# Attention over a sorted edge list: passes over the edges in rounds of a third of a batch, with a fifth kv buffer

## The chip, the cores and the metric

One NeuronCore of one Trainium2 chip runs the whole program. The metric is the device time of one execution in microseconds (us). The kernel before took 3732.03 us, the median of three runs.

## The reference, cut to what matters

A graph of 6250 nodes and 106,250 edges, which come sorted by destination, goes through two layers of attention along its edges; a mixture of 8 experts over the nodes follows. Only the attention is touched here. Per layer:

```python
q, k, v = (x @ W.T + b for each of q, k, v)          # 4 heads of 16 channels
logits = (q[dst] * k[src]).sum(-1) / 4
m = segment_max(logits, dst)
e = exp(logits - m[dst])
denom = segment_sum(e, dst)
out = segment_sum(v[src] * (e / denom[dst])[..., None], dst) + x @ Ws.T + bs
```

## The kernel before, in words

The program has five stages: a setup (projections and tables of indices), an edge pass for layer 0, a node stage, an edge pass for layer 1, and the experts. The change is in `edge_phase`, which runs once per layer and is one program with five instruction streams that meet by semaphores alone. Nothing reorders it: each engine does what its own Python loop writes, in that order.

The edges stand in slots of 128, all with destinations in one tile of 128 nodes. A pass has 880 slots, in 44 **batches** of 20. A batch falls into three **thirds** of 7, 7 and 6 slots (`SUBS`). Batch `b` goes through these steps:

- **GpSimd (POOL)**, L656 to L664: for each slot one indirect DMA reads the k and v rows of 128 source nodes into `kv[b % KV]`. Before it reuses a buffer it waits until the batch that had it is weighed (`weighted`).
- **VectorE (DVE)**: `make_to_edge` (L754) compares the slot's places with the partition number, which gives a 0/1 matrix `to_edge`. On **TensorE (PE)** `spread_q` (L670) multiplies it with q, so that each edge has its q in `psQ`. `logits` (L762) waits for both `psQ` and the gathered k, multiplies them into `kq`, and sums over channels.
- PE turns the logits of a batch (`turn_logits`). On DVE `segments` (L774) takes running maxima, PE spreads their ends (`spread_ends`, into `psS`), and `maxima` (L788) joins them across slots into `top` and writes `gap`. **ScalarE (ACT)** takes the exponentials, PE turns them back, ACT copies them to `weight`.
- The maximum can grow from batch to batch: `limits` and `factors` (DVE), `growth` (ACT) and `spread_factor` (PE) give the factor with which `rescale` (L816) corrects the running sum.
- Per third: `make_to_node` (L825, a 0/1 matrix the other way), `weigh` (L835, v times weight into `wv`), on ACT `put_weights`, on PE `sum_slots` (L710, into `psP`), and on DVE `add` (L843), a chain of one addition per slot that carries the running sum from slot to slot in `run[b % 2]`.
- **SyncE (SP)**, L632 to L653: loads `places` and `mask` of a batch (`load`) and stores `run` of a finished batch to memory (`store`), in one queue. The first addition of batch `b` waits until the store of batch `b - 2` has landed, since it writes the same half of `run` (L846).

The order around the change: DVE, PE and ACT each loop over `i`, and in pass `i` work on three batches at once: batch `i` is new (`to_edge`, `spread_q`, `logits`), batch `i - 1` is in the middle (`segments`, `maxima`), batch `i - 2` is old (`make_to_node`, `weigh`, `sum_slots`, `add`). The loops are at L722 (PE), L858 (DVE) and L929 (ACT). In this order DVE's `maxima` comes a few instructions after `segments` of the same pass, with PE's `spread_ends` in between.

In layer 0, ACT and DVE also split 24 blocks of expert weights into a high and a low part beside the pass (`w_top`, `w_rest`, L898 to L902 and L940 to L949).

Of the kernel before, what the change touches and what calls it, by code (L numbers as in the profile page):

```python
# [16 lines left out]
P = 128  # L17
N, E, D = 6250, 106250, 256
HEADS, CH = 4, 16
HC = HEADS * CH  # L20
# [13 lines left out]
BATCH = 20  # L34
# [43 lines left out]
def build(nc, d):  # L78
# [10 lines left out]
    with ExitStack() as whole:  # L89
# [451 lines left out]
        def edge_sem(name):  # L541
            return whole.enter_context(nc.semaphore(name))

        KV = 4
        kv_in = [[edge_sem(f"kv_in{i}_{j}") for j in range(NSUB)] for i in range(KV)]
        places_in = [edge_sem(f"places_in{i}") for i in range(2)]
        mask_in = [edge_sem(f"mask_in{i}") for i in range(2)]
# [14 lines left out]
        def load_sums(eng, regs, g, layer):  # L562
            tiles = range(GROUP * g, GROUP * (g + 1))
            eng.reg_load(regs, end_at[0:1, tiles.start:tiles.stop])  # L564
            for t, r in zip(tiles, regs):
                end = eng.snap(r, min_val=0, max_val=SLOTS)
                eng.dma_start(acc[:, t, :], run_t[bass.ds(end, 1)].rearrange("o p c -> (o p) c")).then_inc(end_loads[g], 16)  # L567


        def edge_phase(layer):  # L570
            with ExitStack() as phase:
                def sb(name, shape, dt=F32):
                    return phase.enter_context(nc.sbuf_tensor(f"{name}_{layer}", shape, dt))
# [51 lines left out]
                splits = layer == 0  # L625
                begin, end = BATCHES * layer, BATCHES * (layer + 1)

                def slots_of(b):
                    return slice(BATCH * (b - begin), BATCH * (b - begin + 1))

                @block.sync
                def _(sp):  # L632
                    def load(b):
                        wait_past(sp, to_edge_made, NSUB * (b - 1))
                        sp.dma_start(places[:, b % 2, :], rel_t[slots_of(b)].rearrange("s e -> (s e)").partition_broadcast(P))\
                            .then_inc(places_in[b % 2], 16)
                        if b >= 2:
                            sp.wait_ge(chain, link(b - 2, "top"))
                        for h in range(HEADS):
                            sp.dma_start(mask[BATCH * h:BATCH * (h + 1), b % 2, :], mask_t[slots_of(b)])\  # L640
                                .then_inc(mask_in[b % 2], 16)

                    def store(b):
                        sp.wait_ge(added, BATCH * (b + 1))
                        sp.dma_start(run_t[slots_of(b)].rearrange("s p c -> p s c"), run[:, b % 2, :, :]).then_inc(sums_out[b % 2], 16)

                    for b in range(begin, end + 3):
                        if b < end:
                            load(b)
                        if b - 3 >= begin:  # L650
                            store(b - 3)
                    for i in range(2):
                        sp.wait_ge(sums_out[i], 16 * (end // 2))  # L653

# [11 lines left out]
                @block.tensor  # L666
                def _(pe):
                    regs = [pe.alloc_register(f"q_at_{layer}_{s}") for s in range(BATCH)]

                    def spread_q(b, j, at):  # L670
                        n = NSUB * b + j
                        pe.wait_ge(to_edge_made, n + 1)
                        wait_past(pe, kq_made, n - 1)
                        pe.sem_inc(passed_pe, 1)
# [47 lines left out]
                    for i in range(begin, end + 2):  # L722
                        new, mid, old = i < end, begin < i <= end, i - 2 >= begin
                        if new:
                            pe.reg_load(regs, q_at[0:1, slots_of(i)])
                            at = [pe.snap(r, min_val=0, max_val=(NT - 1) * HC) for r in regs]
                        if mid:
                            turn_logits(i - 1)
                        if new:
                            spread_q(i, 0, at)  # L730
                        if old:
                            if i - 2 > begin:
                                spread_factor(i - 2)
                            sum_slots(i - 2, 0)
                        if mid:
                            spread_ends(i - 1)
                        if new:
                            spread_q(i, 1, at)
                        if mid:
                            spread_change(i - 1)  # L740
                            turn_ex(i - 1)
                        if old:
                            sum_slots(i - 2, 1)
                        if new:
                            spread_q(i, 2, at)
                        if old:
                            sum_slots(i - 2, 2)

                @block.vector
                def _(dve):  # L750
# [107 lines left out]
                    for i in range(begin, end + 2):  # L858
                        new, mid, old = i < end, begin < i <= end, i - 2 >= begin
                        if new:  # L860
                            make_to_edge(i, 0)
                        if old:
                            make_to_node(i - 2, 0)
                            weigh(i - 2, 0)
                        if mid:
                            segments(i - 1)
                        if new:
                            make_to_edge(i, 1)
                        if old:
                            make_to_node(i - 2, 1)  # L870
                        if mid:
                            maxima(i - 1)
                        if old:
                            weigh(i - 2, 1)
                        if mid:
                            limits(i - 1)
                        if new:
                            logits(i, 0)
                        if old:
                            if i - 2 > begin:  # L880
                                rescale(i - 2)
                            add(i - 2, 0)
                        if mid:
                            factors(i - 1)
                        if new:
                            make_to_edge(i, 2)
                        if old:
                            make_to_node(i - 2, 2)
                            weigh(i - 2, 2)
                        if new:  # L890
                            logits(i, 1)
                        if old:
                            add(i - 2, 1)
                        if new:
                            logits(i, 2)
                        if old:
                            add(i - 2, 2)
                        if splits and mid and i <= n_parts:  # L898
                            dve.wait_ge(w_topped, i)
                            if i >= 2:  # L900
                                dve.wait_ge(w_out, 32 * (i - 1))
                            dve.tensor_tensor(w_rest[:, :], w_raw[:, :], w_top[:, :].bitcast(F32), ALU.subtract).then_inc(w_rested, 1)  # L902

                @block.scalar
                def _(act):
# [23 lines left out]
                    for i in range(begin, end + 2):  # L929
                        mid, old = begin < i <= end, i - 2 >= begin  # L930
                        if old:
                            put_weights(i - 2, 0)
                            put_weights(i - 2, 1)
                        if mid:
                            exponentials(i - 1)
                            take_ex(i - 1)
                            growth(i - 1)
                        if old:
                            put_weights(i - 2, 2)
                        if splits and mid and i <= n_parts:  # L940
# [3 lines left out]
                        if splits and i < n_parts:  # L944
                            if i >= 1:
                                act.dma_start(w_raw[:, :], d["expert_w"][i]).then_inc(w_in, 16)
                            act.wait_ge(w_in, 16 * (i + 1))
                            wait_past(act, w_out, 32 * i)
                            act.activation(w_top[:, :], w_raw[:, :], ACT.Copy).then_inc(w_topped, 1)  # L949
# [706 lines left out]
```

## Time and profile before

| | before |
|---|---|
| median of three runs | 3732.03 us (3731.3 to 3739.07) |
| profiled execution, its own time | 3728.42 us |
| its span, first to last instruction | 3726.4 us |
| first and last gather of layer 0's pass start at | 129.1 us, 1325.9 us |
| first and last gather of layer 1's pass start at | 1448.4 us, 2635.6 us |
| last addition of layer 1's pass | 2671.3 us |

The profiled execution's own time is 2.0 us above its span (what lies around the first and the last instruction) and 3.6 us below the median. Layer 1's pass holds nothing but the steps above; layer 0's also has the splitting of weights. The expert stage starts at about 2677 us and isn't touched.

### The profile page before, as it was taken

To read this page: it belongs to the slowest core of one execution; us is meant where nothing else is said; L and a number is where in the kernel's file an instruction comes from. 1 tells how busy PE (TensorE), PEld (TensorE's weight loads), DVE (VectorE), ACT (ScalarE), POOL (GpSimd) and SP (SyncE) were. 2 spreads that over 40 slices of the span, in tenths; PEclk is the share of its full clock that TensorE was granted. 3 is DMA by queue.
4 is the path that set the end of the run, shared out by engine and by line. 5 is a ranking of instruction groups with operands and counts; after the bars stand their busy time and mean duration, and the time that the engine had idled before them with its cause. 6 is when DMAs were issued, how large, how long until landed. Compare 5 with 4: busy or idle time off the path is not lost. (4 is left out here: it accounts for less than half of the span.)

```text
span 3726.4 us, 53970 instructions
## 1 busy us (share of the span) xinstructions
PE 2608.8 (70%) x15561; PEld 2307.9 (62%) x15561; DVE 2206.7 (59%) x5968; ACT 796.1 (21%) x1665; POOL 1907.3 (51%) x1832
## 2 busy tenths in 40 slices
PE   6355665558766656566665666666459999999999
PEld 4245555547655544455555555555349889889898
DVE  6455666557766653566666666666435555555565
ACT  0000000000000001000000000000036666666665
POOL 2577777777777725777777777777200000000000
PEclk8555555555555555555555555555569999999999
DMA  5344444454444432354444444444420000000000
GB/s 174 104 120 121 120 120 122 124 136 115 110 97 108 96 66 83 80 110 95 104 101 99 107 96 110 95 110 95 125 96 1 21 21 1 21 21 1 21 11 11
DMA packets 370325, 313.79 MB, mean 84 GB/s; under 512 B 277755, under 2 KB 311443, under 8 KB 370048
## 3 DMA queue, kind: packets, MB, share of 16 engines
q1 hardware_dynamic: 289264, 159.56, 17.7%
q0 software_dynamic: 58432, 122.90, 13.0%
q10 hardware_dynamic: 22352, 27.74, 2.8%
q8 instruction: 162, 2.65, 0.3%
q14 instruction: 115, 0.94, 0.1%
HBM read 222.38 MB, written 87.67 MB: 83 GB/s over the span
## 5 line engine op out<-in xcount | busy, mean ns | idle before, releaser
L662 POOL DMA_INDIRECT kv<-kv_table,ix_all x1760 | 1848.3, 1050 | 547.4 <-issue 536.2
L718 PE MATMUL psP<-wv,to_node 128*128 128x68 f32 x3520 | 815.6, 424 | 175.5 <-ACT wv L918 172.5
L718 PEld LDWEIGHTS psP<-wv,to_node 128*128 128x128 f32 x3520 | 770.4, 330 | 201.0 <-issue 187.4
L677 PE MATMUL psQ<-q_sb,to_edge 128*128 x5280 | 584.5, 235 | 338.6 <-DVE to_edge L758 335.8
L677 PEld LDWEIGHTS psQ<-q_sb,to_edge 128*128 128x128 bf16 x5280 | 474.6, 114 | 465.7 <-issue 387.8
L855 DVE SCALAR_TENSOR_TENSOR run<-run,keep_all,psP 128x68 f32<-128x68 f32 x1672 | 474.9, 284 | 56.8 <-PE psP L718 3.3
L1528 DVE TENSOR_TENSOR hid_lo_x<-full_x,hid_hi_x 128x448 fp32r<-128x448 f32 x448 | 277.7, 623 | 293.9 <-ACT hid_hi_x L1409 289.5
L1212 POOL DMA_DIRECT2D x_x<-in_x x7 | 6.6, 948 | 841.1 <-DVE total_x L1572 799.6
L1409 ACT ACTIVATE full_x<-psH_x,offset_x,scale_x 128x448 f32<-128x448 f32 x448 | 332.4, 742 | 326.8 <-PE psH_x L1263 326.6
L766 DVE TENSOR_TENSOR kq<-kv,psQ 128x448 f32<-128x448 f32 (+1 forms) x264 | 156.3, 592 | 392.2 <-DMA kv<-kv_table,ix_all 391.0
L1409 ACT ACTIVATE hid_hi_x<-psH_x,offset_x,scale_x 128x448 fp32r<-128x448 f32 x448 | 332.7, 743 | 0.0
L686 PE MATMUL psL<-identity,logit 128*80 128x128 f32 x88 | 38.3, 435 | 374.1 <-DVE logit L770 373.7
L790 DVE CUSTOM_DVE_ANT_0 junk<-psS,joins 80x21 f32<-80x21 f32 x88 | 15.6, 177 | 441.2 <-PE psS L690 441.2
L831 DVE TENSOR_TENSOR to_node<-columns,rel_all 128x896 f32<-128x896 f32 (+1 forms) x264 | 273.0, 1034 | 0.0
L909 ACT ACTIVATE ex<-gap 80x128 f32<-80x128 f32 x88 | 27.2, 309 | 1149.5 <-DVE gap L803 1149.5
L686 PEld LDWEIGHTS psL<-identity,logit 128*80 128x80 f32 x88 | 12.5, 142 | 391.0 <-DVE logit L770 391.0
L1261 PE MATMUL psO_x<-w_hi_x,hid_hi_x 128*128 128x256 f32 x784 | 223.8, 286 | 11.7 <-DVE hid_lo_x L1528 11.7
L1572 DVE SCALAR_TENSOR_TENSOR total_x<-psO_x,gate_x,total_x 128x256 f32<-128x256 f32 x343 | 161.8, 482 | 99.5 <-PE psO_x L1263 95.4
L1263 PE MATMUL psO_x<-w_hi_x,hid_lo_x 128*128 128x256 f32 x784 | 220.3, 281 | 0.0
L1262 PE MATMUL psO_x<-w_lo_x,hid_hi_x 128*128 128x256 f32 x784 | 220.1, 281 | 0.0
L918 ACT ACTIVATE wv<-weight 128x28 f32<-128x28 f32 (+1 forms) x264 | 61.2, 241 | 593.9 <-PE psP L718 581.4
L1261 PE MATMUL psH_x<-y_hi_x,w_hi_x 128*128 128x448 f32 x448 | 170.9, 381 | 13.9 <-issue 12.5
(258 smaller groups left out, 3755.4 us busy)
## 6 DMA issues: line engine op xcount, KB each, us to landing
run_table<-run SPq DMA_DIRECT2D x88, 680.0 KB, 7.4
places<-place_table SPq DMA_DIRECT2D x88, 640.0 KB
kv<-kv_table,ix_all POOLq DMA_INDIRECT x1760, 2.6
xT<-in_xT ACTq DMA_DIRECT2D x7, 896.0 KB, 6.8
x_sb<-in_x SPq DMA_DIRECT2D x7, 896.0 KB, 5.6
x_x<-in_x POOLq DMA_DIRECT2D x7, 896.0 KB, 5.8
out<-total_x SPq DMA_DIRECT2D x7, 896.0 KB, 4.6
w_raw<-in_expert_w ACTq DMA_DIRECT2D x24, 256.0 KB, 9.4
```

Source lines behind the costliest of these rows:

```text
L662: pool.indirect_dma_start(kv[:, b % KV, s, :], None, kv_t, bass.IndirectOffsetOnAxis(ix_all[:, slots_of(b).start + s:slots_of(b).start + s ...
L677: ins = pe.matmul(psQ[n % 2][:, ts(i, HC)], to_edge[:, n % 2, i, :], q_sb[:, k, :, :].rearrange("p i c -> p (i c)")[:, bass.ds(at[s], HC)] ...
L718: ins = pe.matmul(psP[n % 2][:, ts(i, OUT)], to_node[:, n % 2, i, :], wv[:, n % 2, i, :, :].rearrange("p h c -> p (h c)"), start=True, sto ...
L766: dve.tensor_tensor(kq[:, n % 2, 0:many * HC].rearrange("p (s c) -> p s c", c=HC), kv[:, b % KV, of, 0:HC], psQ[n % 2][:, 0:many * HC].rea ...
L831: dve.tensor_tensor(to_node[:, n % 2, 0:many, :], columns[:, :].unsqueeze(1).to_broadcast([P, many, P]), rel_all[:, at:at + many].unsqueez ...
L855: ins = dve.scalar_tensor_tensor(to, so_far, keep_all[:, first + s:first + s + 1], part, ALU.mult, ALU.add)
L1261: pe.matmul(out, a_hi, b_hi, start=first, stop=False)
L1262: pe.matmul(out, a_hi, b_lo, start=False, stop=False)
L1263: return pe.matmul(out, a_lo, b_hi, start=False, stop=last)
L1409: act.activation(to, psH[n % len(psH)][:, 0:HTOK], ACT.Relu, bias=offset[:, layer, at:at + 1], scale=scale[:, layer, at:at + 1]).then_inc( ...
L1528: dve.tensor_tensor(hid_lo[layer][:, m, of], full[:, n % 4, :], hid_hi[layer][:, m, of].bitcast(F32), ALU.subtract).then_inc(parted, 1)
L1572: dve.scalar_tensor_tensor(total[:, u, :], psO[n % len(psO)][:, 0:D], gate[:, u, e:e + 1], so_far[:, u, :], ALU.mult, ALU.add).then_inc(ad ...
```

## The change

The loops now run over rounds `n`, one per third of a batch. In round `n` each step works on the third that lies a fixed number of rounds behind: `make_to_edge` and `spread_q` on third `n + 1`, `logits` on third `n`, `make_to_node`, `weigh`, `put_weights` and `sum_slots` on third `n - 7`, `add` on third `n - 8`. `segments` of batch `i - 1` stands in the second round of batch `i`, `maxima` in the third, `limits`, `growth` and `factors` in the first two rounds after. `kv` has five buffers. To make room, `run` of layer 0 lies in `skip`, which isn't in use then. SP stores batch `b - 5` instead of `b - 3` behind the loads of batch `b`.

```diff
-        KV = 4
+        KV = 5
...
+        TO_WEIGH, TO_ADD = 7, 8
+        STORE_LAG = 5
...
-                run = sb("run", [P, 2, BATCH, OUT])
+                if layer == 0:
+
+                    run = skip[:, :, :].rearrange("p i c -> p (i c)")[:, 0:2 * BATCH * OUT].rearrange("p (u s c) -> p u s c", u=2, c=OUT)
+                else:
+                    run = sb("run", [P, 2, BATCH, OUT])
...
+                rounds = range(NSUB * begin, NSUB * end + TO_ADD)
+
+
+                def behind(n, lag):
+                    return divmod(n - lag, NSUB) if NSUB * begin <= n - lag < NSUB * end else None
...
-                    for b in range(begin, end + 3):
+                    for b in range(begin, end + STORE_LAG):
                         if b < end:
                             load(b)
-                        if b - 3 >= begin:
-                            store(b - 3)
+                        if b - STORE_LAG >= begin:
+                            store(b - STORE_LAG)
...
+                    spread_q(begin, 0)
+                    for n in rounds:
+                        i, third = divmod(n, NSUB)
+                        if third == 0 and ongoing(i - 1):
                             turn_logits(i - 1)
...
+                        if behind(n, -1):
+                            spread_q(*behind(n, -1))
+                        if third == 1 and ongoing(i - 1):
                             spread_ends(i - 1)
...
+                        if behind(n, TO_WEIGH):
+                            sum_slots(*behind(n, TO_WEIGH))
...
+                    make_to_edge(begin, 0)
+                    for n in rounds:
+                        i, third = divmod(n, NSUB)
+                        if behind(n, -1):
+                            make_to_edge(*behind(n, -1))
+                        if third == 0 and ongoing(i - 2):
+                            limits(i - 2)
+                        if third == 1 and ongoing(i - 2):
+                            factors(i - 2)
+                        if third == 1 and ongoing(i - 1):
                             segments(i - 1)
...
+                        if third == 2 and ongoing(i - 1):
                             maxima(i - 1)
...
+                        if behind(n, TO_WEIGH):
+                            make_to_node(*behind(n, TO_WEIGH))
+                            weigh(*behind(n, TO_WEIGH))
+                        if behind(n, 0):
+                            logits(*behind(n, 0))
+                        if behind(n, TO_ADD):
+                            b, j = behind(n, TO_ADD)
+                            if j == 0 and b > begin:
+                                rescale(b)
+                            add(b, j)
```

The first place is on DVE, where `segments` and `maxima` of a batch stand among the matrices of the thirds (layer 1). Before:

```order
L758 TENSOR_SCALAR to_edge<-places,place 128x896 [waits q_spread,places_in0]
L831 TENSOR_TENSOR to_node<-columns,rel_all 128x896 [waits summed]
L840 TENSOR_TENSOR wv<-kv,weight 128x28x16 [waits summed,ex_taken]
L777 SCALAR_TENSOR_TENSOR up<-mask,psL 80x128 [waits mask_in1,turned]
L780 SCALAR_TENSOR_TENSOR seg<-mask,up 80x128 [waits chain]
L783 TENSOR_TENSOR ends<-own_slot,seg 80x20 [waits chain]
L785 TENSOR_TENSOR ends<-own_slot,seg 80x20
L758 TENSOR_SCALAR to_edge<-places,place 128x896 [waits q_spread,places_in0]
L831 TENSOR_TENSOR to_node<-columns,rel_all 128x896 [waits summed]
L790 ISA junk,into<-psS,joins 80x21 [waits ends_spread]
```

Now, from the second round of a batch on:

```order
L769 TENSOR_SCALAR to_edge<-places,place 128x768 [waits q_spread,places_in0]
L824 SCALAR_TENSOR_TENSOR factor<-grown,follows 1x4 [waits grown_made]
L788 SCALAR_TENSOR_TENSOR up<-mask,psL 80x128 [waits mask_in0,turned]
L791 SCALAR_TENSOR_TENSOR seg<-mask,up 80x128 [waits chain]
L794 TENSOR_TENSOR ends<-own_slot,seg 80x20 [waits chain]
L796 TENSOR_TENSOR ends<-own_slot,seg 80x20
L842 TENSOR_TENSOR to_node<-columns,rel_all 128x896 [waits summed]
L851 TENSOR_TENSOR wv<-kv,weight 128x28x16 [waits summed,ex_taken]
L777 TENSOR_TENSOR kq<-kv,psQ_1 128x448 [waits kv_in3_1,q_spread]
```

In this round `segments` has come between `to_edge` and `to_node`, `weigh` follows each `to_node`, and the instruction that needs `ends_spread` has left the neighbourhood of `segments`.

The second place, also on DVE, is from `top` (which lets SP go on) to the first addition of a batch (which needs SP's store, `sums_out`). Before:

```order
L799 SCALAR_TENSOR_TENSOR top<-mask,outof,merged 80x128
L803 TENSOR_TENSOR gap<-psL,top 80x128 [waits ex_made,chain]
L804 SCALAR_TENSOR_TENSOR change<-top,own_slot,ends 80x1
L840 TENSOR_TENSOR wv<-kv,weight 128x28x16 [waits summed,ex_taken]
L809 TENSOR_SCALAR limit<-psS 1x4 [waits change_spread]
L766 TENSOR_TENSOR kq<-kv,psQ_1 128x448 [waits kv_in2_0,q_spread]
L770 TENSOR_REDUCE logit<-kq 128x7x4 [waits turned,kq_made]
L820 SCALAR_TENSOR_TENSOR carry<-psF,run 128x68 [waits added,factor_spread]
L855 SCALAR_TENSOR_TENSOR run<-carry,keep_all,psP_1 128x68 [waits sums_out0,added,summed,carried]
```

Now:

```order
L810 SCALAR_TENSOR_TENSOR top<-mask,outof,merged 80x128
L814 TENSOR_TENSOR gap<-psL,top 80x128 [waits ex_made,chain]
L815 SCALAR_TENSOR_TENSOR change<-top,own_slot,ends 80x1
L842 TENSOR_TENSOR to_node<-columns,rel_all 128x896 [waits summed]
L851 TENSOR_TENSOR wv<-kv,weight 128x28x16 [waits summed,ex_taken]
L777 TENSOR_TENSOR kq<-kv,psQ_1 128x384 [waits kv_in3_2,q_spread]
L781 TENSOR_REDUCE logit<-kq 128x6x4 [waits turned,kq_made]
L831 SCALAR_TENSOR_TENSOR carry<-psF,run 128x68 [waits added,factor_spread]
L866 SCALAR_TENSOR_TENSOR run<-carry,keep_all,psP_1 128x68 [waits sums_out0,added,summed,carried]
```

The rows between are much the same. What moved is the batch: before, `top` is of batch `i - 1` and the addition of batch `i - 2`; now they are still of `i - 1` and `i - 2`, but the store that the addition waits for (batch `i - 4`) has gone to stand in SP's queue behind the masks of batch `i + 1`, which wait for just this `top`. Before, it stood behind the masks of batch `i - 1`, which wait for `top` of batch `i - 3`.

## Rows read from the trace of the kernel before

**Rows 1.** The page: the span, and busy time of each engine.

```profile
span 3726.4 us, 53970 instructions
PE 2608.8 (70%) x15561; PEld 2307.9 (62%) x15561; DVE 2206.7 (59%) x5968; ACT 796.1 (21%) x1665; POOL 1907.3 (51%) x1832
```

**Rows 2.** 1490 to 2608 us: the gathers (ns min/median/max), POOL's idle time, busy us by engine.

```profile
L662 POOL DMA_INDIRECT kv<-kv_table,ix_all x827: 947/952/2528, 1490.3 to 2607.9; - x166
POOL kv L662 <- issue: 252.0, 827, 0.3
1490.00:2608.00 1118.00, 709.94 (x4426) 618.52 (x4426) 708.29 (x2086) 57.01 (x246) 866.02 (x827) 0.50 0.44 100
```

**Rows 3.** All gathers: page group; POOL's waits for DVE; busy us by engine (PE, PEld, DVE, ACT, POOL).

```profile
L662 POOL DMA_INDIRECT kv<-kv_table,ix_all x1760 | 1848.3, 1050 | 547.4 <-issue 536.2
POOL kv L662 <- DVE wv L840: 2.7, 3, 2.0
129.10:1326.90 1197.80, 744.64 (x4660) 646.82 (x4660) 740.85 (x2190) 70.80 (x282) 928.05 (x880) 0.50 0.46 115
1448.40:2636.60 1188.20, 744.01 (x4660) 646.71 (x4660) 735.20 (x2166) 59.44 (x257) 920.26 (x880) 0.50 0.44 100
```

**Rows 4.** Timeline, layer 1, two bursts of matrices (start us, us, engine, line).

```profile
1803.57 1.07 DVE L831 TENSOR_TENSOR to_node<-columns,rel_all 128x896 f32<-128x896 f32 x1
1803.74 1.74 POOL L662 DMA_INDIRECT kv<-kv_table,ix_all  x1 [0.30 <-issue]
1804.57 0.61 DVE L840 TENSOR_TENSOR wv<-kv,weight 128x448 f32<-128x448 f32 x1
...
1806.18 0.44 DVE L758 TENSOR_SCALAR to_edge<-places,place 128x896 bf16<-128x896 bf16 x1
1806.55 1.08 DVE L831 TENSOR_TENSOR to_node<-columns,rel_all 128x896 f32<-128x896 f32 x1
...
1807.05 1.40 POOL L662 DMA_INDIRECT kv<-kv_table,ix_all  x1 [0.30 <-issue]
```

**Rows 5.** Timeline, layer 0, the burst of a third of six slots.

```profile
1316.78 0.40 DVE L758 TENSOR_SCALAR to_edge<-places,place 128x768 bf16<-128x768 bf16 x1
1316.81 2.54 POOL L662 DMA_INDIRECT kv<-kv_table,ix_all  x1 [0.30 <-issue]
1317.10 0.94 DVE L831 TENSOR_TENSOR to_node<-columns,rel_all 128x768 f32<-128x768 f32 x1
...
1317.97 0.54 DVE L840 TENSOR_TENSOR wv<-kv,weight 128x384 f32<-128x384 f32 x1
```

**Rows 6.** Waits, 1490 to 2608 us (us in total, times, longest us).

```profile
DVE kq L766 <- DMA kv<-kv_table,ix_all: 246.9, 95, 7.0
...
DVE junk L790 <- PE psS L690: 127.8, 41, 3.3
```

**Rows 7.** Timeline around one `top`; then all stores of `run`, issue and landing.

```profile
1811.38 0.34 DVE L799 SCALAR_TENSOR_TENSOR top<-mask,outof,merged 80x128 f32<-80x128 bf16 x1
1811.74 2.20 SPq L640 DMA_DIRECT2D mask<-mask_table  x4
...
1812.08 0.61 DVE L840 TENSOR_TENSOR wv<-kv,weight 128x448 f32<-128x448 f32 x1
...
1812.70 0.62 DVE L766 TENSOR_TENSOR kq<-kv,psQ 128x448 f32<-128x448 f32 x1
...
L645 SPq DMA_DIRECT2D run_table<-run x88: 372/406/410, 210.9 to 2671.3; - x88
...
DMA to landing us min/median/max: 5.6/7.4/8.6
```

**Rows 8.** Every `to_node` of both passes (ns min/median/max).

```profile
L831 DVE TENSOR_TENSOR to_node<-columns,rel_all x264: 937/1079/1089, 183.0 to 2665.1; 128x896 f32<-128x896 f32 x88, 128x768 f32<-128x768 f32 x44
```

**Rows 9.** End of layer 1's pass: busy us from the last `kq` on; the last additions.

```profile
2639.22:2671.32 32.10, 20.50 (x90) 19.10 (x90) 25.56 (x77) 1.64 (x7) 0.00 (x0) 0.50 0.20 44
...
2669.43 1.89 DVE L855 SCALAR_TENSOR_TENSOR run<-run,keep_all,psP 128x68 f32<-128x68 f32 x6 [0.82 <-PE psP L718]
```

More of the change, by code:

```diff
@@ L626, in edge_phase, with ongoing @@
                 begin, end = BATCHES * layer, BATCHES * (layer + 1)
+                rounds = range(NSUB * begin, NSUB * end + TO_ADD)
+                def behind(n, lag):
+                    return divmod(n - lag, NSUB) if NSUB * begin <= n - lag < NSUB * end else None
+                def ongoing(b):
+                    return begin <= b < end
                 def slots_of(b):
@@ L668, in _, with spread_q @@
                     regs = [pe.alloc_register(f"q_at_{layer}_{s}") for s in range(BATCH)]
-                    def spread_q(b, j, at):
+                    at = []
+                    def spread_q(b, j):
                         n = NSUB * b + j
+                        if j == 0:
+                            pe.reg_load(regs, q_at[0:1, slots_of(b)])
+                            at[:] = [pe.snap(r, min_val=0, max_val=(NT - 1) * HC) for r in regs]
                         pe.wait_ge(to_edge_made, n + 1)
@@ L720, in sum_slots @@
                         ins.then_inc(summed, 1)
[L722 to L727, printed above, removed]
-                            turn_logits(i - 1)
[L729 to L735, printed above, removed]
+                    spread_q(begin, 0)
+                    for n in rounds:
+                        i, third = divmod(n, NSUB)
+                        if third == 0 and ongoing(i - 1):
+                            turn_logits(i - 1)
+                        if behind(n, -1):
+                            spread_q(*behind(n, -1))
+                        if third == 1 and ongoing(i - 1):
                             spread_ends(i - 1)
-                        if new:
-                            spread_q(i, 1, at)
-                        if mid:
+                        if third == 1 and ongoing(i - 2) and i - 2 > begin:
+                            spread_factor(i - 2)
+                        if third == 2 and ongoing(i - 1):
                             spread_change(i - 1)
                             turn_ex(i - 1)
[L742 to L747, printed above, removed]
+                        if behind(n, TO_WEIGH):
+                            sum_slots(*behind(n, TO_WEIGH))
                 @block.vector
@@ L856, in add @@
                             ins.then_inc(added, 1)
[L858 to L865, printed above, removed]
-                            segments(i - 1)
[L867 to L871, printed above, removed]
-                            maxima(i - 1)
[L873 to L901, printed above, removed]
@@ new lines, in _ @@
+                    make_to_edge(begin, 0)
[8 more added lines that the diff above has]
+                        if third == 1 and ongoing(i - 1):
+                            segments(i - 1)
+                        if third == 2 and ongoing(i - 1):
+                            maxima(i - 1)
+                        if behind(n, TO_WEIGH):
[8 more added lines that the diff above has]
+                            add(b, j)
+                        if splits and third == 2 and i < n_parts:
+                            dve.wait_ge(w_topped, i + 1)
+                            if i >= 1:
+                                dve.wait_ge(w_out, 32 * i)
@@ L928, in _ @@
                         act.dma_start(w_raw[:, :], d["expert_w"][0]).then_inc(w_in, 16)
[L929 to L934, printed above, removed]
+                    for n in rounds:
+                        i, third = divmod(n, NSUB)
+                        if behind(n, TO_WEIGH):
+                            put_weights(*behind(n, TO_WEIGH))
+                        if third == 0 and ongoing(i - 2):
+                            growth(i - 2)
+                        if third == 2 and ongoing(i - 1):
                             exponentials(i - 1)
                             take_ex(i - 1)
[L937 to L940, printed above, removed]
+                        if splits and third == 0 and 1 <= i <= n_parts:
                             act.wait_ge(w_rested, i)
@@ L943, in _ @@
                             act.dma_start(w_lo_t[i - 1], w_rest[:, :].bitcast(F32)).then_inc(w_out, 16)
-                        if splits and i < n_parts:
-                            if i >= 1:
+                            if i < n_parts:
                                 act.dma_start(w_raw[:, :], d["expert_w"][i]).then_inc(w_in, 16)
+                        if splits and third == 1 and i < n_parts:
                             act.wait_ge(w_in, 16 * (i + 1))
```

## The prediction, on record before the changed kernel ran

> **What bounds the kernel now.** I read the busy times first: no engine is busy for more than 70% of the span [rows 1], so the answer lies in the stages. The chain of waits that ended last can't help, as it only covers the stage after the edge passes; so I took the two edge passes by windows, and in them the waits of each engine. In a steady stretch of layer 1 POOL's busy time (866.0 us) and its gaps of about 0.3 us between two gathers (252.0 us) add up to the whole stretch, 1118.0 us [rows 2]. POOL waits for nothing there, and over both passes it waited for a free kv buffer three times, 2.7 us in all [rows 3]. DVE is the other way round: 17.1 us busy per batch (708.29 us over 827 gathers, 20 to a batch, so 41.35 batches [rows 2]), 6.0 us waiting for gathers and 3.1 us waiting for PE's `psS` [rows 6], of a batch time of 27.0 us. So both passes last as long as POOL needs to issue 880 gathers, plus the end in which the last batches are worked off. The rounds and the fifth buffer are aimed at waits that cost nothing now.
>
> What then can change? A gather takes 0.952 us in the median but 1.05 in the mean [rows 2, 3]. The excess is 1848.3 - 1760 x 0.952 = 173 us over both passes, 1.96 us per batch. It comes from DVE. The gather at 1803.74 falls into `to_node` and ends at 1805.48, 0.84 us after that `to_node` ends (1804.64); that at 1807.05 ends at 1808.45, 0.82 us after its `to_node` [rows 4]. So a gather that starts while such a matrix is being made stands still until its end and then needs 0.83 us more, that is 0.95 less the 0.12 that have passed: I count a hold from the gather's start to the end of the DVE operation, less 0.13. In the first case `weigh` was already running and the gather got in between; in the burst of a six-slot third the gather at 1316.81, just behind the start of `to_edge`, was held through `to_edge`, `to_node` and `weigh`, and ended at 1319.35, 0.84 us after `weigh` [rows 5]. An operation that starts during a gather does not matter to it: the gather between the two ran from 1805.78 (0.30 after 1805.48) to 1806.75 (0.30 before 1807.05), 0.97 us, though `to_edge` began at 1806.18 [rows 4]. The change moves just these operations, so here is where it can gain or lose.
>
> **The change part by part.**
>
> 1. *Fifth buffer:* removes at most the 2.7 us [rows 3]; POOL is already ahead. I take 0.
>
> 2. *`psS` wait, 3.1 us per batch of DVE:* goes, since `maxima` stands a round after `segments`. DVE then reaches the next gather earlier and waits longer for it: worth 0 while POOL sets the pace. The same holds for PE's and ACT's waits. The cover is POOL's pace; without it DVE would need 17.1 us and its remaining waits per batch.
>
> 3. *Holds.* With 0.952 + 0.305 = 1.257 us from one gather to the next, a lone operation of length d holds a gather for (d - 0.13)^2 / (2 x 1.257) on average, if it falls anywhere. Lengths: `to_edge` 0.44 (0.40 for six slots), `to_node` 1.08 (0.94), `weigh` 0.61 (0.54) [rows 4, 5]; one follows another some 0.08 before its end. As a rule for the borders I take what these rows show: after a seven-slot `to_node` the gather gets in, through `to_edge` into `to_node`, and through a six-slot `to_node` into `weigh`, it doesn't.
> Before, per batch: two bursts `to_edge`, `to_node` of seven slots: a start in `to_edge` (chance 0.31/1.257 = 0.25) is held 1.16 us, a start in `to_node` (0.71) 0.5 us: 0.65 each. The lone `weigh`: 0.09. The six-slot burst: 0.21 x 1.46 + 0.64 x 0.87 + 0.04 = 0.91. The small operations `seg`, `merged` and `top` with two tensors: about 0.07. Sum 2.37; measured 1.96, so the recipe gives 1.2 times too much, and I scale by 0.83.
> After: in the second and third round `to_edge` stands alone in front of `segments` or `maxima` (0.03 to 0.04), then `to_node` and `weigh` of seven slots: 0.76 x 0.475 + 0.24 x 0.38 = 0.45. With the small ones 0.51 and 0.53. In the first round `to_edge`, `limits`, `to_node`, `weigh` of six slots: 0.25 x 1.55 + 0.64 x 0.88 = 0.95. Sum 1.99, scaled 1.65. That is 0.31 us less per batch, over 88 batches **-27 us**.
> The borders are the weak point. If a gather got in at each, the same sums give 1.37 after (-52 us against 1.96); if at none, 2.89 (+82 us). Scaled to what they give for before (1.29 and 3.04), these two would be +11 and -9. I take the rule seen in the rows, and keep the two unscaled figures as ends.
>
> 4. *The store.* `add` of a batch waits for the store of the batch two before. Before, that store was issued a whole batch earlier. Now SP issues it behind four mask loads that wait for the `top` which DVE writes in the same round. The nearest rows: masks 2.20 us of issue after `top`, then a store that lands 7.4 us (5.6 to 8.6) after its issue [rows 7]. That is 9.7 us from `top` to the addition. DVE has in between `gap`, `change` (0.4), `to_node` (1.0), `weigh` (0.5), `kq` and its sum (1.1) and `carry` (0.2): 3.2 us. So DVE stands still for 6.5 us per batch, where the diff promises no such wait; behind it queue seven additions, the next `to_edge` and `to_node`, and so PE's `spread_q` and `sum_slots`. DVE's batch becomes 17.1 + 6.5 + some 0.3 of gaps = 23.9 us, against POOL's 1.257 x 20 + 1.65 = 26.8 us. It stays hidden, with 2.9 us to spare: I take 0. The cover goes at a landing of about 10.3 us; each us beyond costs 88 us. Between 5.6 and 8.6 it is 0.
>
> 5. *The ends of the passes.* From the last `kq` to the last addition DVE takes 32.1 us, of which it is busy 25.6 [rows 9]. Now it has one third more to weigh there (0.87 + 0.46) and two more to add (14 x 0.31, [rows 9], and `carry`): 5.9 us more. The waits (6.5 us) mostly go, as each step needs only what was handed over a round ago: 31.5 to 34.5 us. I take +1.5 us per pass, **+3 us**; bounds -1 and +5.
>
> The setup, the node stage and the experts are not touched: 0.
>
> The Trainium skill (SBUF — State Buffer, section "SBUF: two separate sides") says that the ports VectorE and GpSimd share are locked for a whole instruction by whichever starts first, and that "the other fully blocks". Taken literally DVE would be held by gathers as well. Yet 264 `to_node` took 937 to 1089 ns, the spread between six and seven slots alone [rows 8]: no gather held one. By that rule each of some nine matrix operations would lose about 0.75 x 0.48 us, DVE's batch would reach 27 us and the wait for the store would show. The measurement decides, and I give it no weight beyond rival B.
>
> Sum: -27 + 3 = -24 us against the profiled execution's own 3728.4 us: 3704.4. The median of the runs stands 3.6 us above that execution, so I expect a median of **3708 us**, 0.6% less.
>
> **The rivals.**
>
> A. *The holds come to the same.* DVE's bursts start at a fixed distance behind a landing gather, so they don't fall anywhere: they may hit the same gathers as before. For it: the scaled variants (+11, -9) lie around nothing. Against it: `to_edge` loses its neighbour in two rounds of three. Time: +3 us from the ends, 3735 us, within 7.5 us of no change.
>
> B. *Slower: the store becomes the bound.* The place is the first addition of each batch, the price 88 us per us of landing beyond 10.3 us. For it: the store now goes out right behind four mask loads and in front of `places`, and in layer 0 beside the weight blocks. Against it: no store of 88 landed later than 8.6 us [rows 7]. With 11 us of landing it is +62 us, and the holds lessen in part: about 3780 us.
>
> C. *Slower: a gather gets in at no border,* as `weigh` now always stands behind `to_node`. 2.89 us per batch: +82 + 3, 3817 us. Against it: it would have given 3.04 before, where 1.96 was measured.
>
> D. *The bursts fall between the starts.* Nearly no holds: below -60 us, under 3668 us.
>
> **How the numbers follow.** The forecast (holds fall by 0.1 to 0.7 us per batch, 3668 to 3724 us) gets 0.52, A 0.24, B 0.14, C 0.08, D 0.02. 0.2% (7.5 us) is about what a measurement of this kernel can tell from no change. Faster: forecast and D, 0.54; same: A, 0.24; slower: B and C, 0.22. The range goes from the forecast's low end, 3668 us, over A to 3765 us, which takes in the near third of B; D, C and the rest of B stay outside, some 0.19.
>
> **What would show it.** Right, step by step: the gaps of 0.3 us and 27 us per batch stay POOL's, so that POOL's busy time and its gaps fill a window of either pass; mean gather 1.03 us in place of 1.05; `psS` leaves DVE's waits, and a wait of the first addition (`run<-carry`) of some 6 us per batch for `run_table<-run` takes its place; DVE still waits for gathers once or twice per batch; 32 to 35 us from the last `kq` to the last addition. Wrong: POOL waiting for `weighted` (B), DVE never waiting for gathers (B), a mean gather of 1.05 (A) or over 1.08 (C).

## The result, and the profile after

The changed kernel took 3841.08 us, the median of eight runs (3833.3 to 3846.93); before took 3730.27 us in eight runs beside them. The ratio is 1.0292, 95% interval 1.0277 to 1.0307: slower by 2.9%. The profiled execution took 3840.62 us. The page of after, against [rows 1]:

```profile
span 3838.6 us, 53970 instructions
PE 2684.4 (70%) x15561; PEld 2374.2 (62%) x15561; DVE 2207.1 (57%) x5968; ACT 802.4 (21%) x1665; POOL 2013.9 (52%) x1832
```

DVE has the same work (2206.7 us before), POOL has 106.6 us more. The gathers on the page, the waits from 1490 to 2608 us (total, times, longest), and both passes by windows (columns as in [rows 3]):

```profile
L679 POOL DMA_INDIRECT kv<-kv_table,ix_all x1760 | 1955.4, 1111 | 545.6 <-issue 537.1
```

```profile
DVE kq L777 <- DMA kv<-kv_table,ix_all: 414.1, 82, 7.6
...
POOL kv L679 <- issue: 240.0, 784, 1.4
...
DVE run L866 <- DMA run_table<-run: 14.1, 5, 4.5
```

```profile
128.40:1374.40 1246.00, 778.20 (x4644) 676.62 (x4644) 740.43 (x2171) 77.59 (x279) 976.86 (x880) 0.50 0.45 111
1499.00:2746.40 1247.40, 778.73 (x4642) 676.60 (x4643) 725.61 (x2147) 58.85 (x254) 978.53 (x880) 0.50 0.40 95
```

POOL's gathers and the 0.3 us gaps between them still fill both passes, and POOL waits for no buffer. The same 1760 gathers take 1955.4 us in place of 1848.3 [rows 3]: +107.1 of the 112.2 us by which the span grew; the ends of the passes make 6.6 (below). DVE waits longer for gathers than before [rows 6]. Above 1760 x 0.952 = 1675.5 us the holds come to 279.9 us, 3.18 us per batch, where before had 1.96. In the timeline of layer 1, a six-slot and a seven-slot burst:

```profile
1870.45 0.94 DVE L842 TENSOR_TENSOR to_node<-columns,rel_all 128x768 f32<-128x768 f32 x1
...
1871.24 1.45 POOL L679 DMA_INDIRECT kv<-kv_table,ix_all  x1 [0.31 <-issue]
1871.32 0.54 DVE L851 TENSOR_TENSOR wv<-kv,weight 128x384 f32<-128x384 f32 x1
...
1876.55 1.08 DVE L842 TENSOR_TENSOR to_node<-columns,rel_all 128x896 f32<-128x896 f32 x1
1876.76 2.23 POOL L679 DMA_INDIRECT kv<-kv_table,ix_all  x1 [0.30 <-issue]
1877.56 0.61 DVE L851 TENSOR_TENSOR wv<-kv,weight 128x448 f32<-128x448 f32 x1
```

The gather at 1876.76 ends at 1878.99, 0.82 us after `weigh` (1878.17): it was held through `to_node` and `weigh` alike. I took all bursts of the trace apart in this way, by the gathers that had started ahead of `weigh` and were still running 0.06 us after `to_node` had ended. One that ends some 0.83 us after `to_node` "got in"; one that ends some 0.83 us after `weigh` was "held through". None of 225 got in ahead of `weigh`; before, 76 of 76 did in the burst in front of `segments` [rows 4], and 12 of 68 in the six-slot one [rows 5]. And the starts don't fall anywhere: of the 167 in seven-slot bursts 160 lie within 0.25 us behind the start of `to_node`, where a start inside it is held longest.

### The profile page after: what moved, and what is told of

Same layout as the page of the kernel before. It is cut to its first block and busy times, and to the rows that moved or that the text cites. A ratio compares the mean times of both kernels' runs of the same rounds, so it can differ in the third digit from the quotient of the medians.

```text
span 3838.6 us, 53970 instructions
## 1 busy us (share of the span) xinstructions
PE 2684.4 (70%) x15561; PEld 2374.2 (62%) x15561; DVE 2207.1 (57%) x5968; ACT 802.4 (21%) x1665; POOL 2013.9 (52%) x1832
## 5 line engine op out<-in xcount | busy, mean ns | idle before, releaser
L679 POOL DMA_INDIRECT kv<-kv_table,ix_all x1760 | 1955.4, 1111 | 545.6 <-issue 537.1
L698 PE MATMUL psQ<-q_sb,to_edge 128*128 x5280 | 686.4, 233 | 601.3 <-DVE to_edge L769 597.6
L698 PEld LDWEIGHTS psQ<-q_sb,to_edge 128*128 128x128 bf16 x5280 | 548.6, 108 | 763.9 <-issue 654.3
L866 DVE SCALAR_TENSOR_TENSOR skip<-skip,keep_all,psP 128x68 f32<-128x68 f32 x836 | 237.4, 284 | 27.6 <-PE psP L739 0.8
L866 DVE SCALAR_TENSOR_TENSOR run<-run,keep_all,psP 128x68 f32<-128x68 f32 x836 | 237.4, 284 | 27.6 <-PE psP L739 0.8
L907 ACT ACTIVATE grown<-limit 1x4 f32<-1x4 f32 x88 | 18.0, 204 | 821.9 <-DVE limit L820 821.9
```

The source lines that it names most:

```text
L679: pool.indirect_dma_start(kv[:, b % KV, s, :], None, kv_t, bass.IndirectOffsetOnAxis(ix_all[:, slots_of(b).start + s:slots_of(b).start + s ...
L698: ins = pe.matmul(psQ[n % 2][:, ts(i, HC)], to_edge[:, n % 2, i, :], q_sb[:, k, :, :].rearrange("p i c -> p (i c)")[:, bass.ds(at[s], HC)] ...
```

## The experiments

Theory: the holds are the whole loss. Rivals: the store, the fifth buffer, DVE's order. All ratios are to before on the same chip, with 95% intervals. Before itself took 3721 to 3750 us (medians) on the chips used, so sums taken from the traces of two chips are rough by some 20 us; the ratios are not.

**Holds taken away (e1, e2, e7).** e1 gives `to_node` and `weigh` one operand in PSUM in place of SBUF (PE copies `columns` there once per pass; the turned `ex` is read in place, in two halves, with the waits that this needs). e2 is the same edit of the kernel before. e7 has the edit in the changed kernel, but `weigh` still reads its weights from SBUF, so that only `columns` moves.

```diff
-    dve.tensor_tensor(to_node[...], columns[:, :].unsqueeze(1)...
+    dve.tensor_tensor(to_node[...], psX[:, P:2 * P].unsqueeze(1)...
...
-    weights = weight[:, b % 2, :]...
+    weights = turned_ex(b)...
```

> Holds theory: the 112 us are gathers held by DVE operations with two tensors in SBUF. Here to_node reads columns, and weigh the weights, from PSUM, so neither has two; to_edge and the small operations of segments and maxima are left (0.1 to 0.4 us of hold per batch). Mean gather 0.96 to 0.98 us, and 3841 less 88 x (3.2 less 0.3), 3570 to 3610 us. Rival (the rounds themselves, with the store that the first addition waits for): the holds don't matter, it stays over 3800 us; or, with the holds gone, DVE becomes the bound and it ends at 3620 to 3720 us, some 100 us above its twin made from the kernel before.

> The same edit to the kernel before, with one more wait of DVE for the turned exponentials. Holds theory: mean gather 0.96 to 0.98 us, 3730 less 88 x (1.96 less 0.3), 3565 to 3605 us, within 15 us of its twin made from the changed kernel, so that the whole difference of 112 us goes. Rival (rounds): some 100 us or more below the twin.

> The changed kernel with only the columns of to_node in PSUM; weigh keeps its two tensors in SBUF. Holds theory: to_node no longer holds; a gather that starts just behind its start runs on, and the next meets at most the last 0.15 us of weigh: 0.2 to 0.5 us of hold per batch, ratio 0.955 to 0.97. If weigh alone makes the holds: no change, ratio 1.03.

Measured: e1 3575.8 us, 0.954 (0.9524 to 0.9555); e2 3658.7 us, 0.9762 (0.9745 to 0.9779); e7 3605.77 us, 0.9672 (0.9651 to 0.9692). e7 came as expected, e1 nearly so. e2 did not: its expectation, 3565 to 3605 us against the 3730 of before, is a ratio of 0.956 to 0.966, and it was not level with e1. The gathers of e1 on its page, one of them in its timeline, and two of DVE's waits over the whole span:

```profile
L683 POOL DMA_INDIRECT kv<-kv_table,ix_all x1760 | 1686.0, 958 | 545.9 <-issue 537.2
```

```profile
1709.57 0.94 DVE L851 TENSOR_TENSOR to_node<-psX,rel_all 128x768 f32<-128x768 f32 x1
1710.38 0.95 POOL L683 DMA_INDIRECT kv<-kv_table,ix_all  x1 [0.30 <-issue]
1710.43 0.53 DVE L860 TENSOR_TENSOR wv<-kv,psX 128x384 f32<-128x384 f32 x1
```

```profile
DVE run L875 <- DMA run_table<-run: 144.4, 39, 5.1
DVE skip L875 <- DMA run_table<-skip: 141.8, 38, 4.8
```

A gather that starts in `to_node` now takes 0.95 us, and the operations are no shorter: the 269.4 us that POOL saves against after are holds. Of these `columns` alone brings 239.2 (1716.2 us of gathers in e7). The rows of e2, of its page and of POOL's and DVE's waits:

```profile
L666 POOL DMA_INDIRECT kv<-kv_table,ix_all x1760 | 1695.7, 963 | 625.2 <-issue 532.3
```

```profile
POOL kv L666 <- DVE wv L849: 84.5, 17, 7.3
```

```profile
DVE junk L796 <- PE psS L695: 451.5, 87, 12.6
```

With the holds gone POOL waits for buffers in the old order, behind a DVE that waits for `psS`; the rounds remove that and are then worth 82.9 us (3658.7 to 3575.8). Nearly all of it lies in layer 0, where ACT and DVE also split weights: 1.364 us from gather to gather in e2 and 1.265 in e1, against 1.264 and 1.261 in layer 1. In e2's layer 0 (129 to 1330 us) DVE waits 319.2 us for `psS`, and PE, which makes it, 186.0 us for ACT's part of `wv`; that the splitting makes ACT late is likely, but no run takes it away. So what the change aims at is real, but was hidden by slow gathers. e1 beats both kernels.

**Buffers and store (e8 to e12).** Edits of one number: `STORE_LAG` 4 (e9) and `KV` 4 (e10) in the kernel of e1, the same two in the changed kernel (e11, e12). e8 is the kernel before with `KV` 5 and, to make room, `run` of layer 0 in `skip`.

```diff
-        KV = 5
+        KV = 4
...
-        STORE_LAG = 5
+        STORE_LAG = 4
```

> The kernel before with the fifth kv buffer alone (run of layer 0 in skip). Holds theory: POOL waited 2.7 us for a buffer in all, so no change, ratio 0.997 to 1.003. Rival (the fifth buffer, or where tensors lie, causes the loss): ratio over 1.01.

> The kernel of e1 with the store of batch b - 4 (before: b - 5) behind the loads of batch b, so that it is issued a batch earlier and the first addition no longer waits for it. Theory (POOL's issue is the bound and DVE's wait for the store, some 3.7 us a batch in e1, is hidden): the time stays that of e1, ratio to before 0.947 to 0.960; only DVE's waits move, from run_table<-run to kv. Rival (the store wait is on the path once the holds are gone): 40 us or more faster, ratio below 0.944.

> The kernel of e1 with four kv buffers. Theory (POOL never waits for a buffer as the weighing comes 7 rounds behind, 2 1/3 batches, and four buffers hold): ratio to before 0.947 to 0.962, POOL waits for weigh less than 10 us. Rival (with the holds gone POOL is far enough ahead that the fifth buffer is needed): ratio above 0.97 and a wait of POOL for wv.

> The changed kernel with the store of batch b - 4 behind the loads of batch b. It takes a hidden wait off DVE and adds no work. Theory (a burst of matrices stands at a fixed distance behind the gather DVE last waited for; the store wait lies behind that in only a few batches): ratio to before 1.02 to 1.04, gathers 1.10 to 1.12 us. Rival (the store wait is what puts the bursts on the gathers' starts): ratio below 1.01. Rival (the store wait itself is the loss): ratio below 1.01 with the gathers as long as in the changed kernel.

> The changed kernel with four kv buffers. Theory (the fifth buffer does nothing, as in e8): ratio to before 1.02 to 1.04, POOL waits for weigh less than 10 us. Rival (the fifth buffer lets POOL run ahead and moves the bursts): ratio outside 1.015 to 1.045.

Measured: e8 0.9996 (0.9983 to 1.0009), e9 0.9558 (0.9537 to 0.958), e10 0.9549 (0.9533 to 0.9565), e11 1.027 (1.0244 to 1.0295), e12 1.0282 (1.0265 to 1.0299). None differs from its parent (the kernel that it edits) beyond the intervals. The fifth buffer does nothing in any of the three kernels, and the store's wait is hidden, in e1 as well, where it is 286 us long.

**Position (e3 to e6).** e3: the kernel before, with `weigh` of the second third right behind its `to_node`. e4: the changed kernel with `weigh` behind `to_edge`, ahead of the small operations. e5 and e6: the changed kernel with two and four useless operations of some 0.23 us ahead of each seven-slot `to_node`.

```diff
 e3:
     make_to_node(i - 2, 1)
+    weigh(i - 2, 1)
     maxima(i - 1)
-    weigh(i - 2, 1)
 e4:
     make_to_edge(*behind(n, -1))
+    weigh(*behind(n, TO_WEIGH))
     limits, factors, segments, maxima
     make_to_node(*behind(n, TO_WEIGH))
-    weigh(*behind(n, TO_WEIGH))
 e5 (e6: range(4)):
+    if third >= 1 and ongoing(i - 1):
+        for turn in range(2):
+            dve.tensor_tensor(idle[...], psL[0:LANES, 0:P], seg[:, :], ALU.subtract)
     if behind(n, TO_WEIGH):
         make_to_node(*behind(n, TO_WEIGH))
```

> The kernel before with one thing of the change alone: the weigh of the second third stands right behind its to_node instead of behind maxima. Holds theory: if a gather isn't let in between to_node and weigh, 0.4 to 0.6 us more hold per batch, 3765 to 3785 us; if it is let in, as in the first burst of the kernel before, 3725 to 3735 us. Rival (rounds): no change, 3730 us.

> The changed kernel with weigh moved from behind to_node to behind to_edge, so that segments and maxima part it from to_node in two rounds of three. Holds theory: runs of 1.6 us fall to 1.08 and about 1.0 us, holds by 0.4 to 1.2 us per batch, 3735 to 3805 us. Rival (rounds): no change, 3841 us.

> The changed kernel with two useless DVE operations (80x128, one tensor in PSUM, about 0.2 us of DVE each) ahead of to_node in the second and third round of a batch. Phase theory: to_node of these rounds starts 0.06 to 0.21 us before a gather starts, in every batch, which is the worst place. Moved by 0.4 us, the gather starts before it, and the next one, 1.26 us on, meets only the end of the run: 0.4 to 0.6 us of hold instead of 1.35, 1.5 to 1.9 us less per batch, 3841 - 150 = about 3690 us (ratio to before 0.98 to 1.00) although DVE has 0.8 us more to do per batch. Rival (starts fall anywhere, the run's length alone counts): no change, ratio 1.03. Rival (DVE is the bound): 0.8 x 88 = 70 us slower, ratio 1.05.

> The same with four useless operations, about 0.85 us. Phase theory: the next gather now starts 0.4 to 0.6 us into the run, hold 0.9 to 1.05 us: 0.6 to 0.9 us less per batch than the changed kernel, ratio 1.005 to 1.02, so slower than with two. Rival (anywhere): 1.03. Rival (DVE is the bound): 140 us slower, ratio 1.07.

Measured: e3 1.0042 (1.0026 to 1.0057), e4 1.0138 (1.0121 to 1.0155), e5 1.0504 (1.0484 to 1.0524), e6 1.0184 (1.0165 to 1.0202). The kernel with more work added is the faster of e5 and e6, so DVE's time isn't the bound; what decides is where the bursts lie. For the gathers held in seven-slot bursts the median start is 0.06 us behind that of `to_node` in after, 0.22 us ahead of it in e5 (162 of 168 start ahead), and 0.52 us behind it in e6. e4 and e6 came as expected. The expectation for e5 failed, and its timeline tells why:

```profile
1869.73 0.48 DVE L885 TENSOR_TENSOR idle<-psL,seg 80x128 f32<-80x128 f32 x2
1869.78 2.79 POOL L680 DMA_INDIRECT kv<-kv_table,ix_all  x1 [0.30 <-issue]
1870.13 1.08 DVE L843 TENSOR_TENSOR to_node<-columns,rel_all 128x896 f32<-128x896 f32 x1
1871.12 0.61 DVE L852 TENSOR_TENSOR wv<-kv,weight 128x448 f32<-128x448 f32 x1
```

The gather starts 0.35 us ahead of `to_node` and is held all the same. In e6 it starts 0.59 us ahead and isn't (first row below); the next one is held for 0.82 us:

```profile
1877.67 0.95 POOL L680 DMA_INDIRECT kv<-kv_table,ix_all  x1 [0.30 <-issue]
1878.26 1.08 DVE L843 TENSOR_TENSOR to_node<-columns,rel_all 128x896 f32<-128x896 f32 x1
1878.93 1.77 POOL L680 DMA_INDIRECT kv<-kv_table,ix_all  x1 [0.30 <-issue]
1879.25 0.61 DVE L852 TENSOR_TENSOR wv<-kv,weight 128x448 f32<-128x448 f32 x1
```

In e3 the second burst becomes a pair (`to_node` and `weigh` back to back), behind which `maxima` has to wait over 2 us for PE; all 84 gathers held there are held through both, while 80 of 80 in the first still get in. Its time lies between the two that were expected, one for a gather let in and one for a gather held. In e4 the pair is gone, and 2.70 us of holds per batch remain (1913.4 us of gathers), more than the 1.96 of before: the pair is a part of the loss, the place of the starts probably another.

**The border between `to_node` and `weigh` (e13 to e18).** All are the changed kernel with the round written in another order; "small" stands for `limits`, `factors`, `segments` and `maxima`, "copy" for a useless copy of 128x1.

```diff
- to_edge, small, to_node, weigh, kq, add          after
+ to_edge, to_node, weigh, small, kq, add          e13
+ small, to_edge, to_node, weigh, kq, add          e14
+ to_node, weigh, small, kq, to_edge, add          e15
+ to_edge, small, to_node, weigh, copy, kq, add    e16
+ to_edge, small, to_node, copy, weigh, kq, add    e17
+ small, to_edge, to_node, weigh, copy, kq, add    e18
```

> The changed kernel with the small operations (limits, factors, segments, maxima) behind weigh in place of ahead of to_node: in each round to_edge, to_node, weigh, small operations, kq, the neighbours that the first burst had before the change. Theory 1 (what stands ahead of to_node decides whether a gather gets in ahead of weigh; to_edge lets it in): gathers held by a seven-slot to_node end 0.83 us behind it, mean gather 1.03 to 1.07 us, ratio to before 0.99 to 1.01. Theory 2 (what stands behind weigh decides): the same here. Theory 3 (neither, the place of the start alone): still held through weigh, ratio 1.02 to 1.05.

> The changed kernel with to_edge behind the small operations: small operations, to_edge, to_node, weigh, kq. Theory 1 (to_edge ahead of to_node lets the gather in): held gathers of seven-slot bursts end 0.83 us behind to_node, ratio 0.99 to 1.02. Theory 2 (a scan or another small operation behind weigh is what lets it in): held through weigh as in the changed kernel, and as to_edge now joins the burst, ratio 1.03 to 1.06. Theory 3: as theory 2.

> The changed kernel with to_node and weigh first in the round, then the small operations, kq, to_edge and the additions. Theory 1 (to_edge ahead of to_node lets the gather in): held through weigh, ratio 1.01 to 1.04. Theory 2 (a small operation behind weigh lets it in): held gathers of seven-slot bursts end 0.83 us behind to_node, ratio 0.98 to 1.01. Theory 3: held through weigh, ratio 1.01 to 1.04.

> The changed kernel with one useless copy of 128x1 (some 0.1 us of DVE) between weigh and kq, nothing else moved. Theory (a ready operation other than kq behind weigh lets a gather in ahead of weigh): gathers held by to_node end 0.83 us behind to_node, not behind weigh; mean gather 1.00 to 1.05 us, ratio to before 0.985 to 1.005, though the kernel has more to do than the changed one. Rival (the place of the small operations in the round is what counts, or their kind): gathers held through weigh, ratio 1.02 to 1.04.

> The same useless copy between to_node and weigh. Theory (the pair is one hold because weigh stands right behind to_node): a gather that starts in to_node ends 0.83 us behind to_node, mean gather 1.00 to 1.05 us, ratio to before 0.985 to 1.005. Rival (what stands behind weigh alone decides, here still kq): held through weigh, ratio 1.02 to 1.04.

> The kernel of e14 (to_edge right ahead of to_node, kq behind weigh) with the useless copy of e16 between weigh and kq. Theory (both neighbours count: to_edge or an addition ahead of the pair, and a small operation behind it, as in e13, e15 and in the first burst before the change): gathers held by to_node end 0.83 us behind to_node in all bursts, mean gather 1.01 to 1.04 us, ratio to before 0.985 to 1.005. Rival (a copy is not like limits, factors, segments and maxima): as e14, ratio 1.02 to 1.03.

Measured, with the gathers that got in between and those held through `weigh`, counted as for after:

| | ratio (95%) | got in | held through | mean gather, us |
|---|---|---|---|---|
| after | 1.0292 (1.0277 to 1.0307) | 0 | 225 | 1.111 |
| e13 | 0.9901 (0.9884 to 0.9917) | 214 | 1 | 1.020 |
| e14 | 1.025 (1.0233 to 1.0267) | 81 | 162 | 1.092 |
| e15 | 0.9886 (0.987 to 0.9903) | 197 | 0 | 1.016 |
| e16 | 1.0278 (1.0252 to 1.0304) | 1 | 226 | 1.114 |
| e17 | 1.0097 (1.0073 to 1.0121) | 61 | 167 | 1.076 |
| e18 | 1.027 (1.0253 to 1.0287) | 31 | 216 | 1.119 |

One burst of e15's timeline and one of e17's:

```profile
1564.62 1.08 DVE L842 TENSOR_TENSOR to_node<-columns,rel_all 128x896 f32<-128x896 f32 x1
1565.19 1.34 POOL L679 DMA_INDIRECT kv<-kv_table,ix_all  x1 [0.30 <-issue]
1565.63 0.62 DVE L851 TENSOR_TENSOR wv<-kv,weight 128x448 f32<-128x448 f32 x1
1566.16 0.14 DVE L824 SCALAR_TENSOR_TENSOR factor<-grown,follows 1x4 f32<-1x4 f32 x1
```

```profile
1871.99 1.08 DVE L843 TENSOR_TENSOR to_node<-columns,rel_all 128x896 f32<-128x896 f32 x1
1872.20 2.30 POOL L680 DMA_INDIRECT kv<-kv_table,ix_all  x1 [0.30 <-issue]
1872.99 0.14 DVE L885 COPY idle<-place 128x1 f32<-128x1 f32 x1
1873.06 0.61 DVE L852 TENSOR_TENSOR wv<-kv,weight 128x448 f32<-128x448 f32 x1
```

In e15 the gather ends at 1566.53, 0.83 us after `to_node`, as in [rows 4]; in e17 at 1874.50, 0.83 us after `weigh`. With the small operations behind `weigh`, ready to run, gathers get in, whatever stands ahead (e13, e15) and wherever they start. So theory 2 held in e13 and e15, and theory 1 fell. With `kq` behind `weigh` they don't get in, but for starts 0.14 to 0.21 us into `to_node` behind a `to_edge` (all of e14's 81, and the 12 of before). That "any small operation will do" fell with e16 and e18, and e17 came between its theory and its rival. In e17 the copy let a gather in at all 61 six-slot pairs and at none of the 167 seven-slot ones. What it is in a neighbour that decides stays open. For this change it is enough that it took the small operations from behind `weigh` to ahead of `to_node`: e13, which puts them back and keeps all else, is 1% faster than before, where the change is 2.9% slower.

## Why the prediction was wrong

The forecast was 3708 us; measured were 3841.08, so the sign was wrong. What bounds the kernel was right: POOL's issue, before and after. Step by step:

1. *Fifth buffer*, 0: right (e8, e10, e12).
2. *`psS` wait*, 0 while POOL sets the pace: right. It is gone from DVE's waits, and DVE waits for gathers instead. e1 against e2 shows what the rounds are worth without the cover.
3. *Holds*, -27 us: **this step failed**, by its border rule and by "if it falls anywhere". It measured +107 us. I took from [rows 4] that a gather gets in "after a seven-slot `to_node`"; the rows said so of bursts with `segments` behind `weigh`, and [rows 5] showed the opposite for the third burst, which has `kq` behind `weigh` in the program. I put the difference down to the number of slots; e13 and e15 show that it is the neighbours. Rival C had the mechanism, with its sign of a mean gather over 1.08 us (measured 1.111), and I discounted it as it would have given 3.04 before. Its 2.89 us per batch measured 3.18, as the starts gather just behind the start of `to_node`. The likely reason is that a DVE burst follows the landing of a gather that `kq` waited for, and POOL's starts follow the holds; e5 and e6 show that the distance moves with what is put in between, not what sets it. The other end, a gather that gets in at each border, was 1.37 us per batch; e13 measured 1795.6 - 1675.5 = 120.1 us, 1.36 per batch. So the recipe of lengths came close, though a match this close is partly luck: in e13, too, the starts don't fall anywhere (68 of 159 in seven-slot bursts lie within 0.25 us behind the start of `to_node`). The border was worth more than the rest of the step. The working's "An operation that starts during a gather does not matter to it" was wrong as well: it was read from one `to_edge`, and in e5 a gather is held by a `to_node` that starts 0.35 us into it. In after that happened once, so it is not where the loss lies.
4. *The store*, 0: the value was right (e11), the picture not. I expected some 6 us of waiting per batch at the first addition; it was 14.1 us in five times over 1118 us. `kq` stands between `top` and that addition, and its wait for gathers covers the store. In e1, where gathers come sooner, the wait shows: 286 us in 77 times, still at no cost (e9).
5. *Ends*, +1.5 us each by the stretch from the last `kq` on, which measured 33.8 us against 32.1 [rows 9]:

```profile
2749.68:2783.48 33.80, 23.74 (x102) 21.88 (x102) 30.86 (x96) 2.34 (x10) 0.00 (x0) 0.50 0.20 42
```

That is +1.7. Another 1.6 us or so per pass lies ahead of it, between the end of the last gather and that `kq` (4.3 us, before 2.7), which the step didn't count. 107.1 + 6.6 - 1.8 (the gaps) = 111.9 of the 112.2 us.

## What to carry to other kernels

Where an engine's issue of indirect DMAs is the bound, look at each long one beside what another engine does at that moment, and at the neighbours of the operations that hold it, before counting waits off the path. A rule read from a few rows has to name everything that differs between them, what stands behind as well as the size. Try first whether an operand can move to where nothing is held: that was worth more than any order, and only then did the shorter waits count.

## What the runs showed of the hardware

- A gather is held by VectorE operations with both tensors in SBUF, and the hold can run on through the next one: in after 2.23 us for a gather that takes 0.95 us alone, in e5 2.79 us from a start 0.35 us ahead of `to_node`. The reverse wasn't seen: 264 `to_node` took 934 to 1084 ns in after. The Trainium skill (SBUF — State Buffer, section "Who interferes with whom") says that a VectorE instruction with at most one SBUF input, outside the 2-port perf modes, does not contend with GpSimd. For `to_node` and `weigh` e1 and e7 agree, 1.111 to 0.958 and 0.975 us. The same section reports a probe in which a `tensor_tensor` did not stall a DMA, and infers the reason; the gathers here differ (2.23 us), and the measurement decides.
- `to_edge`, which reads one tensor and one number per partition from SBUF, holds gathers as well: in e1, of 56 that started in it 20 took over 1.0 us, up to 1.18, and ended some 0.83 us after it. Why, no run shows.
- Which neighbours let a gather in between two such operations is told above; why, no run shows.
